# A perceiver layer with routed experts: GpSimd's chunk 6 and the overflow table in other places, the router's SiLUs in PSUM

**Profiler page.** One profiled execution on the slowest core, in us unless ns is written; L12 is line 12 of the kernel. 1 busy time (PEld: TensorE's weight loads), 2 busy tenths in 40 slices (PEclk: granted clock), 3 DMA queues, 4 the chain that ended last, 5 costly groups with the idle time before them and its releaser, 6 DMA issues.

```text
span 235.9 us, 7176 instructions
## 1 busy us (share of the span) xinstructions
PE 217.1 (92%) x2927; PEld 179.7 (76%) x2927; DVE 160.7 (68%) x332; ACT 131.6 (56%) x299; POOL 141.8 (60%) x106
## 2 busy tenths in 40 slices
PE   0899999999999999899899997999999999999791
PEld 0757776788888879785468486899999999998681
DVE  1965763776959582778696899896987565564342
ACT  2304785586666764655467474478876443444130
POOL 1789129999798946493310009989799979700000
PEclk9999999999999999999999999999999999999997
DMA  6926930414505231405000005466580000000002
GB/s 196 263 35 224 394 99 4 164 46 153 178 3 181 45 138 28 153 6 179 4 0 3 0 3 181 178 197 235 174 291 1 4 3 3 0 3 4 4 4 94
DMA packets 18168, 22.85 MB, mean 97 GB/s; under 512 B 3450, under 2 KB 15826, under 8 KB 18130
## 3 DMA queue, kind: packets, MB, share of 16 engines
q1 hardware_dynamic: 18130, 22.33, 29.1%
HBM read 21.79 MB, written 0.52 MB: 95 GB/s over the span
## 4 chain that ended last, share of the span: by engine, by line
PE 74%; DVE 13%; POOL 5%; issue 3%; DMA 2%; ACT 2%; DVEq 0%; ACTq 0%; POOLq 0%
PE ps L987 13%; PE ps L970 13%; PE ps L724 7%; PE ps L707 6%; PE ps L805 5%; PE ps L689 4%; PE ps L678 4%; PE ps L654 4%; PE ps L1013 4%; PE ps L928 3%; PE ps L647 2%; PE ps L595 2%; PE ps L626 2%; DMA xs<-in_x_dram 2%; POOL wp L499 2%
## 5 line engine op out<-in xcount | busy, mean ns | idle before, releaser
L499 POOL TENSOR_TENSOR wp<-stage,wp 128x2048 f16<-128x2048 f32 x13 | 53.1, 4084 | 0.9
L493 POOL TENSOR_SCALAR stage<-stage 128x2048 f32<-128x2048 f32 x14 | 28.4, 2027 | 22.6 <-DVE wp L1365 19.8
L1247 ACT ACTIVATE ps<-ps,biasT 128x128 f32<-128x128 f32 x96 | 26.5, 350 | 20.1 <-PE ps L970 20.1
L987 PE MATMUL ps<-wp,hp 128*128 128x256 f16 (+1 forms) x288 | 36.0, 273 | 0.0
L1580 DVE CAST hp<-ps 128x512 f16<-128x512 f32 x24 | 16.5, 687 | 21.6 <-ACT ps L1247 21.6
L987 PEld LDWEIGHTS ps<-wp,hp 128*128 128x128 f16 x288 | 27.0, 98 | 2.7
L1107 ACT ACTIVATE prob<-ps,nmax 128x256 f32<-128x256 f32 x64 | 25.2, 478 | 6.7 <-DVE nmax L1371 6.4
L1371 DVE TENSOR_REDUCE nmax<-ps 128x4 f32<-128x1024 f32 x16 | 19.5, 1222 | 11.3 <-PE ps L654 11.2
L970 PE MATMUL ps<-xg,wp 128*128 128x128 f16 x384 | 22.7, 219 | 0.9 <-DVE hp L1582 0.9
L1093 ACT ACTIVATE wp<-stage 128x2048 f16<-128x2048 f32 x10 | 19.2, 1920 | 6.1 <-DMA stage<-in_L_ffn_w_dram 6.1
L970 PEld LDWEIGHTS ps<-xg,wp 128*128 128x128 f16 x384 | 21.5, 98 | 1.0 <-issue 1.0
(11 more groups left out here) (196 smaller groups left out, 452.4 us busy)
## 6 DMA issues: line engine op xcount, KB each, us to landing
stage<-in_L_ffn_w_dram SPq DMA_DIRECT2D x16, 1024.0 KB, 5.2
ctx_ring<-in_ctx_dram SPq DMA_DIRECT2D x4, 512.0 KB, 5.4
stage<-in_L_ffn_rw_dram SPq DMA_DIRECT2D x1, 1024.0 KB, 7.5
xs<-in_x_dram SPq DMA_DIRECT2D x1, 512.0 KB, 4.3
out_dram<-xn SPq DMA_DIRECT2D x4, 128.0 KB, 2.2
wraw<-in_L_xattn_q_w_dram SPq DMA_DIRECT2D x1, 256.0 KB, 4.5
wraw<-in_L_xattn_k_w_dram SPq DMA_DIRECT2D x1, 256.0 KB, 4.8
wraw<-in_L_xattn_v_w_dram SPq DMA_DIRECT2D x1, 256.0 KB, 5.0
```

The lines of the kernel that those rows point to most:

```text
L493: pool.tensor_scalar(w, w, WSCALE, 1.0, ALU.mult, ALU.mult).then_inc(chunk_scaled, 1)
L499: pool.tensor_tensor(lo, stage[:, k % STAGE, :], hi, ALU.subtract).then_inc(split_lo_p, 1)
L987: m = pe.matmul(ps[:, bank, 0:D], hp[:, b % 2, hl, hc, :], weights(expert(b), 2 + wl, hc * D, D), start=(hc == 0 and hl == 1), stop=(hc == ...
L1247: m = act.activation(piece, piece, ACT.Silu, bias=bias, scale=1 / WSCALE)
```

**Old kernel.**

| what | before |
|---|---|
| median of 3 runs | 237.64 us (237.25 to 237.96) |
| the profiled execution, its own time | 238.13 us |
| its span in the trace | 235.9 us |
| TensorE (PE) busy | 217.1 us, 92% of the span |
| VectorE (DVE) busy | 160.7 us, 68% |
| GpSimd (POOL) busy | 141.8 us, 60% |
| ScalarE (ACT) busy | 131.6 us, 56% |
| the chain of waits that ended last | PE 74%, DVE 13%, POOL 5% |

**Reference program.**

```python
def reference(x, ctx_1024, mask_BxS2_ik0, ...):              # x (8, 64, 256), ctx_1024 (8, 256, 256), f32
    x = x + xattn(layernorm(x), ctx_1024, mask, ...)          # 16 heads of 16
    x = x + attn(layernorm(x), Uq, Vq, bq, Uk, Vk, bk, ...)   # self attention, 8 heads of 32
    x = x + ffn(layernorm(x), ...)
    return x

def ffn(x, rw1, rb1, rw2, rb2, w1, b1, w2, b2):
    EMB, HID, E, TOPK = (256, 1024, 8, 2)
    logits = silu(x @ rw1 + rb1) @ rw2 + rb2                  # the router
    k_logits, k_index = jax.lax.top_k(logits, TOPK)
    k_prob = jax.nn.softmax(k_logits, axis=-1)
    out = zeros_like(x)
    for e in range(E):
        we = jnp.sum(jnp.where(k_index == e, k_prob, 0.0), axis=-1)
        h = silu(x @ w1[e] + b1[e]) @ w2[e] + b2[e]
        out = out + we[:, None] * h
    return out
```

**Modification.** Three things are placed anew. GpSimd's split of weight chunk 6 stood before the third layer norm and now stands behind that norm's last root, beside the router. The router's SiLUs are written back to their PSUM banks, four in turn instead of three, instead of to a float32 tile in SBUF, and VectorE reads them there; the last tile's two halves likewise. The overflow table moves from before the first block into VectorE's block loop: the owners behind block 1's output, the places behind block 3's; the three engines that need the number of extra blocks load it from block 4's turn on. Its intermediate tiles lie in a PSUM bank, and one copy of them in SBUF.

```diff
@@ -126,21 +126,10 @@
         count = sb("count", [P, E])
-        over = sb("over", [P, E, 3])
-        extra = sb("extra", [P, 1 + E])
-        jump = sb("jump", [P, 1 + E])
-        extra_to = sb("extra_to", [1, E])
         place = sb("place", [P, NT, E])
-        own_slot = sb("own_slot", [P, NT, E])
-        skip = sb("skip", [P, NT, E])
-        gslot = sb("gslot", [P, NT, E])
-        slot12 = sb("slot12", [P, 2, NT, E])
-        slot = sb("slot", [P, 2, NT])
         extra_base = sb("extra_base", [P, EXTRA])
-        extra_at = sb("extra_at", [P, 2 * NT, EXTRA])
         extra_place = sb("extra_place", [P, NT, EXTRA])
-        owner3 = sb("owner3", [1, EXTRA, E])
-        owner_f = sb("owner_f", [1, EXTRA])
+        extra_sb = sb("extra_sb", [P, 2 * NT, EXTRA])
         owner = sb("owner", [1, EXTRA + 1], I32)
@@ -200,7 +189,6 @@
-        r32 = onehotT[:, 0:3, :].rearrange("p a n -> p (a n)").bitcast(F32).rearrange("p (a n) -> p a n", a=2)
         attn.close()
@@ -219,6 +207,36 @@
         ps = es.enter_context(nc.psum_tensor("ps", [P, 8, 512], F32))
+        table = ps[:, 7, P:]
+        at = [0]
+        def tb(*shape, rows=P):
+            n = 1
+            for d in shape:
+                n *= d
+            piece = table[0:rows, at[0]:at[0] + n]
+            at[0] += n
+            assert at[0] <= 512 - P
+            names = "abc"[:len(shape)]
+            if len(shape) == 1:
+                return piece
+            return piece.rearrange(f"p ({' '.join(names)}) -> p {' '.join(names)}", **dict(zip(names[1:], shape[1:])))
+        over = tb(E, 3)
+        extra = tb(1 + E)
+        jump = tb(1 + E)
+        extra_to = tb(E, rows=1)
+        own_slot = tb(NT, E)
+        skip = own_slot
+        gslot = tb(NT, E)
+        slot12 = tb(2, NT, E)
+        slot = tb(2, NT)
+        extra_at = tb(2 * NT, EXTRA)
+        extra_in = tb(NT, EXTRA)
+        owner3 = tb(EXTRA, E, rows=1)
+        owner_f = tb(EXTRA, rows=1)
@@ -306,6 +324,7 @@
         owner_ready = sem("owner_ready")
+        extra_copied = sem("extra_copied")
         we_ready = sem("we_ready")
@@ -329,6 +348,10 @@
         stored = sem("stored")
+        def router_bank(hc):
+            return (0, 1, 2, 4)[hc % 4]
@@ -445,7 +468,6 @@
             pool.memset(minus_one[:, :], -1.0)
-            pool.memset(extra[:, 0:1], 0.0)
             link(pool.iota(behind[:, :], pattern=[[-1, E]], base=E - 2, channel_multiplier=0,
@@ -534,10 +556,11 @@
             add_value_bias(3)
-            split(6)
             for t in range(NT):
...
                 pool.wait_ge(xn_ready, xn_count(2, t))
+                if t == TAIL:
+                    split(6)
                 pool.wait_ge(x3p_hi, t + 1)
@@ -829,9 +852,9 @@
                     pe.wait_ge(x3t_lo_out, TAIL)
-                if hc >= 3:
-                    pe.wait_ge(r1_act, hc - 2)
-                router_products(ps[:, hc % 3, early], hc, early).then_inc(r1_done, 1)
+                if hc >= 4:
+                    pe.wait_ge(r1_lo, hc - 3)
+                router_products(ps[:, router_bank(hc), early], hc, early).then_inc(r1_done, 1)
@@ -1037,9 +1060,10 @@
-            pe.wait_ge(owner_ready, 1)
-            extras = pe.value_load(owner[0:1, EXTRA:], min_val=0, max_val=EXTRA)
             for b in range(E - 1):
+                if b == 4:
+                    pe.wait_ge(owner_ready, 1)
+                    extras = pe.value_load(owner[0:1, EXTRA:], min_val=0, max_val=EXTRA)
                 load_expert(b + 2)
@@ -1207,9 +1231,8 @@
                 act.wait_ge(r1_done, hc + 1)
-                if hc >= 2:
-                    act.wait_ge(r1_lo, hc - 1)
-                act.activation(r32[:, hc % 2, :], ps[:, hc % 3, 0:TAIL * P], ACT.Silu,
+                piece = ps[:, router_bank(hc), 0:TAIL * P]
+                act.activation(piece, piece, ACT.Silu,
                                bias=biasT[:, RB + hc:RB + hc + 1], scale=1 / WSCALE).then_inc(r1_act, 1)
@@ -1221,8 +1244,8 @@
                     hc = 4 * half + i
-                    m = act.activation(h32[:, half, i * P:(i + 1) * P], ps[:, (3, 5)[half], i * P:(i + 1) * P],
-                                       ACT.Silu, bias=biasT[:, RB + hc:RB + hc + 1], scale=1 / WSCALE)
+                    piece = ps[:, (3, 5)[half], i * P:(i + 1) * P]
+                    m = act.activation(piece, piece, ACT.Silu, bias=biasT[:, RB + hc:RB + hc + 1], scale=1 / WSCALE)
                 m.then_inc(r1_act, 1)
@@ -1259,9 +1282,10 @@
             hidden(0)
-            act.wait_ge(owner_ready, 1)
-            extras = act.value_load(owner[0:1, EXTRA:], min_val=0, max_val=EXTRA)
             for b in range(E - 1):
+                if b == 4:
+                    act.wait_ge(owner_ready, 1)
+                    extras = act.value_load(owner[0:1, EXTRA:], min_val=0, max_val=EXTRA)
                 with used(b + 2):
@@ -1471,9 +1495,10 @@
                 dve.wait_ge(r1_act, hc + 1)
-                dve.tensor_copy(rh[:, 0, hc, 0:TAIL * P], r32[:, hc % 2, :]).then_inc(r1_hi, 1)
+                src = ps[:, router_bank(hc), 0:TAIL * P]
+                dve.tensor_copy(rh[:, 0, hc, 0:TAIL * P], src).then_inc(r1_hi, 1)
                 dve.wait_ge(r1_hi, hc + 1)
-                dve.tensor_tensor(rh[:, 1, hc, 0:TAIL * P], r32[:, hc % 2, :], rh[:, 0, hc, 0:TAIL * P],
+                dve.tensor_tensor(rh[:, 1, hc, 0:TAIL * P], src, rh[:, 0, hc, 0:TAIL * P],
                                   ALU.subtract).then_inc(r1_lo, 1)
@@ -1493,7 +1518,7 @@
                 hcs = slice(4 * half, 4 * half + 4)
-                src = h32[:, half, :].rearrange("p (c n) -> p c n", c=4)
+                src = ps[:, (3, 5)[half], :].rearrange("p (c n) -> p c n", c=4)
                 dve.tensor_copy(rh[:, 0, hcs, TAIL * P:], src).then_inc(r1_hi, 1)
@@ -1536,33 +1561,47 @@
+            def owners():
+                dve.memset(extra[:, 0:1], 0.0)
+                link(dve.tensor_reduce(extra[:, 1:], over[:, :, :], AX.X, ALU.add))
+                link(dve.tensor_tensor_scan(jump[:, :], minus_one[:, :], extra[:, :], float(E), ALU.add, ALU.add))
+                link(dve.tensor_tensor(extra_to[:, :], jump[0:1, 1:], behind[0:1, :], ALU.subtract))
+                link(dve.tensor_tensor(owner3[:, :, :], extra_to[0:1, :].unsqueeze(1).broadcast_to([1, EXTRA, E]),
+                                       iota_f[0:1, 0:EXTRA].unsqueeze(2).broadcast_to([1, EXTRA, E]), ALU.is_le))
+                link(dve.tensor_reduce(owner_f[:, :], owner3[:, :, :], AX.X, ALU.add))
+                dve.tensor_copy(owner[:, EXTRA:], extra_to[0:1, E - 1:E])
+                dve.tensor_scalar(owner[:, 0:EXTRA], owner_f[:, :], float(E - 1), None, ALU.min).then_inc(owner_ready, 1)
             def place_extras():
-                link(dve.tensor_reduce(extra[:, 1:], over[:, :, :], AX.X, ALU.add))
-                link(dve.tensor_tensor_scan(jump[:, :], minus_one[:, :], extra[:, :], float(E), ALU.add, ALU.add))
-                dve.tensor_tensor(own_slot[:, :, :], place[:, :, :],
-                                  own_base[:, :].unsqueeze(1).broadcast_to([P, NT, E]), ALU.add)
-                link(dve.scalar_tensor_tensor(out=skip[:, :, :], in0=place[:, :, :],
-                                              scalar=float(P), in1=jump[:, 0:E].unsqueeze(1).broadcast_to([P, NT, E]),
+                link(dve.scalar_tensor_tensor(out=skip[:, :, :], in0=place[:, :, :], scalar=float(P),
+                                              in1=jump[:, 0:E].unsqueeze(1).broadcast_to([P, NT, E]),
                                               op0=ALU.is_gt, op1=ALU.mult))
                 link(dve.scalar_tensor_tensor(out=gslot[:, :, :], in0=skip[:, :, :], scalar=float(P),
-                                              in1=own_slot[:, :, :], op0=ALU.mult, op1=ALU.add))
+                                              in1=place[:, :, :], op0=ALU.mult, op1=ALU.add))
+                link(dve.tensor_tensor(gslot[:, :, :], gslot[:, :, :],
+                                       own_base[:, :].unsqueeze(1).broadcast_to([P, NT, E]), ALU.add))
                 for k in range(2):
-                    m = dve.tensor_tensor(slot12[:, k], pick[:, k], gslot[:, :, :], ALU.mult)
+                    m = dve.tensor_tensor(slot12[:, k], gslot[:, :, :], pick[:, k], ALU.mult)
                 link(m)
                 link(dve.tensor_reduce(slot[:, :, :], slot12[:, :, :, :], AX.X, ALU.add))
                 link(dve.tensor_tensor(extra_at[:, :, :],
...
                                        extra_base[:, :].unsqueeze(1).broadcast_to([P, 2 * NT, EXTRA]), ALU.subtract))
-                link(dve.scalar_tensor_tensor(out=extra_at[:, :, :], in0=extra_at[:, :, :], scalar=1.0,
-                                              in1=extra_at[:, :, :], op0=ALU.is_ge, op1=ALU.mult))
-                link(dve.scalar_tensor_tensor(out=extra_at[:, :, :], in0=extra_at[:, :, :], scalar=float(P),
```

(46 more changed lines are left out.)

**After the run.** New time over old: 0.9938, so faster.

The kernel took 235.63 us, the median of 18 runs (234.71 to 237.42), against 237.68 us in 18 runs of before. The medians differ by 2.05 us; the ratio, taken over the executions and not from the medians, is 0.9938, with a 95% interval from 0.991 to 0.9967, so 0.8 to 2.1 us faster. The profiled execution took 235.61 us.

What follows compares the result with a forecast made beforehand. TensorE was taken to set the pace almost everywhere, waiting in three short stretches. Savings of 0.15 us (self attention less router) and 1.65 us (experts' start) sum to 1.8, so 237.64 becomes 235.85 us, range 234.9 to 236.9.

Steps and rivals of the forecast that it cites:

- The start of the experts: Before block 1: without the overflow table, TensorE's waits of 0.17, 0.54 and 0.94 us go, saving 1.65 us.
- The table costs nothing in the blocks: Blocks 2 and 4: the table's work, about 1.2 and 2.9 us, falls into VectorE's idle time at no cost.
- Self attention: Before the third layer norm: VectorE no longer waits for GpSimd's root behind chunk 6; router starts about 0.4 us earlier.
- The router: Router's last two pairs: slower casts from PSUM lose some 0.25 us, leaving about 0.15 of 0.4 us.
- No collision of chunk 6 with the pairs: Router: GpSimd's split of chunk 6 was expected not to stretch VectorE's pairs reading PSUM, about 1.05 us each.
- the strongest way to the other side: Router: chunk 6 stretches VectorE's pairs to 1.5 us, losing about 4 us, ending near 239.8; slower given 0.07.

**Why the prediction was right.**

The main cause of the gain is the overflow table's place. It held VectorE for 3.3 us ahead of the first turned one-hot, and TensorE waited behind it three times. In blocks 2 and 4 it costs nothing that can be seen, and the stretch from the first gather to block 1's hidden products fell from 9.98 to 8.11 us. The table moved alone gave a ratio of 0.991 to before (0.987 to 0.9951), the whole change 0.9938 (0.991 to 0.9967), and all of the change but the table 1.0027 (0.998 to 1.0074), which is no faster than before.

- *The start of the experts, 1.65 us forecast.* 1.87 us measured. The forecast was the sum of TensorE's three waits (0.17, 0.54, 0.94), and all three are gone. The forecast had the experts' start free of waits; in fact one of 0.35 us for ScalarE's copy of the gathered tile came up. The gain is larger all the same, because three groups that do not wait now start 0.16 to 0.17 us before the modelled end of the one ahead (at 138.08, where the hidden products run to 138.25; at 138.84 and 139.74 likewise), 0.50 us together, and a gap of 0.07 us ahead of one of them (140.71 to 140.78 before) is gone: 1.65 + 0.07 + 0.50 - 0.35 = 1.87. That the sum came within 0.2 us is partly luck: what it left out on either side nearly cancels.
- *The table costs nothing in the blocks.* Right: 86.54 us before, 86.37 after, within the 0.3 us by which the blocks differ between kernels with the same work there. Its work took 1.3 and 2.6 us, forecast were 1.2 and 2.9. In the block loop TensorE waits for VectorE at none of the table's operations.
- *Self attention, 0.4 us forecast.* 0.43 measured (20.72 to 20.29), and with chunk 6 put back alone 20.71: VectorE stands 0.41 us for the reciprocal root, which GpSimd reaches only behind the chunk.
- *The router, 0.25 us lost.* 0.24 measured (13.28 to 13.52), and by the step that the forecast named, the last tile's two pairs, but almost all by the second of them: its cast from PSUM took 0.69 us in place of 0.43, while the first one's delay went into a wait for ScalarE. The eight earlier casts, 0.55 us in place of 0.35, cost TensorE nothing: the 72 products beside them took 6.74 us before and after, without a wait. On VectorE's casts the Trainium skill, "VectorE: DVE Perf Modes" (Why PSUM operands drop a tier), says that a PSUM operand bars the mode that reads with both SBUF ports, so that float32 runs at single rate; by that rule the trace agrees, 0.55 against 0.35 us and 0.69 against 0.43.
- *No collision of chunk 6 with the pairs.* Right, and this was the strongest way to the other side. With the pairs reading PSUM the casts took 0.55 us with chunk 6 beside them and without. With the pairs reading SBUF, as they had, a cast took 4.21 us, the router 20.0 us, and the kernel 242.3, where the same kernel with chunk 6 ahead of the norm had 13.28 and 235.5. So the slower casts buy the chunk's new place; on their own they are a loss of 0.24 us. The forecast put the price of a collision at about 4 us; it is 6.5: TensorE stood 0.49 and 3.58 us for SiLUs, and its clock was then at 0.50 for some 6.8 us. On that wait the Trainium skill, "SBUF — State Buffer" (Who interferes with whom), says that VectorE and GpSimd share one pair of ports under a lock for a whole instruction, which a cast can take in a two-port mode and an operation with two SBUF inputs needs beside a GpSimd instruction that reads SBUF, and one with at most one SBUF input in plain mode does not. By that rule all three forms come out as the trace has them: the SBUF cast and the SBUF subtraction stood until GpSimd's instruction ended, the PSUM pair did not.

The parts sum to 1.87 + 0.43 - 0.24 = 2.06 us; forecast were 1.8, and the medians differ by 2.05, but the ratio's interval is 0.8 to 2.1, so that so close a match is not evidence. Two things that the forecast did not have lie between the parts and one execution. The start and the end differ by 2 us between executions, which hides parts of 0.2 to 0.4 us from the medians: the router's and chunk 6's share (0.43 - 0.24 = 0.2 us) is seen only in its own stretches, and the table alone is as fast as the whole within what was measured. And in the profiled execution TensorE's clock fell behind the last logits, which took back 1.06 us. That is not in the median: the mean granted clock was 0.985 there and 0.995 or more in 11 of the 18 executions, and 3.4 us at 0.50 alone take 0.007 off the mean, so that these 11 had no such fall; their median is 235.66 us, that of the other seven 235.61. The clock fell there in two of the three profiled executions with the router's SiLUs in PSUM (after the change, and with chunk 6 put back, but not with the table put back) and in none of the three with them in SBUF; that is too few to show that the change brings it, or that it doesn't.

**What to carry to other kernels.**

Look for serial bookkeeping that stands ahead of a pipeline's first stage and is needed only blocks later: what moving it gives is about the sum of the waits behind it (1.87 us here, where they were 1.65), provided that the engine has room in the later blocks and nothing downstream waits there. Before GpSimd work is put beside VectorE work, see what VectorE reads: the same casts took 0.35 us alone and up to 4.2 us beside GpSimd from SBUF, and 0.55 us in either case from PSUM. Judge small parts by the stretch of the trace that they act in, not by the median, where executions scatter by more than the parts are worth.

**What the hardware showed that was not expected.**

- TensorE's granted clock fell to 0.50 for 3.4 us while it was busy: it had worked for 14 us without a gap over 0.15 us (from 113.39 to 127.76) and was doing filler products. In the kernel before, with the same products in the same order, it stayed at 1.00, and so it did with the table alone put back, where the starts lay as far apart to 0.01 us. Products meant to hold the clock did not hold it, and at half clock (eight in 3.37 us, before in 1.89) they became the path themselves. What set it off stays open.
- VectorE stood for GpSimd's whole instruction where both worked on SBUF: a cast of 0.35 and a subtraction of 0.56 us took 4.21 and 2.14, each ending 0.2 to 0.4 us behind the GpSimd instruction, which itself was hardly longer (4.24 against 4.08 us).
